# Four offset registers of the next slot tile set one at a time instead of together, and the choice of experts stored tile by tile

## The chip, the cores and the metric

The kernel runs on one core of a Trainium2 chip. The metric is device time in microseconds (us); a run is one execution of the whole program. Five engines work side by side: TensorE (PE; its weight loads are listed apart as PEld), VectorE (DVE), ScalarE (ACT), GpSimd (POOL) and SyncE (SP), which only issues DMAs and waits here. Every engine has a sequencer that takes its instructions in order, carries out register instructions itself and hands matmuls and the like on.

## The reference

A graph layer with eight edge types is followed by a mixture of experts, both added to their input:

```python
x = x + relu(einsum(mean over (node, type) of layernorm(x)[src], W) + layernorm(x) @ W_root + bias)
logits = layernorm(x) @ Wr + br
top_p, top_idx = top_k(softmax(logits), 2); weights = top_p / top_p.sum()
xe = layernorm(x) * ln_g[e] + ln_b[e]
h = gelu(xe @ W1[e] + b1[e]); y = h @ W2[e] + b2[e]
x = x + sum over the two chosen experts of weight * y
```

There are 3125 nodes of 256 features, 50000 edges, 8 experts and a hidden width of 1024.

## The kernel before

The program has four stages, each with a block of instructions for every engine. The first multiplies the normalized nodes with all eight edge weights and stores the table of products; the second gathers its rows for the edges and sums them by node (until about 656 us); the third normalizes again, computes the logits, chooses two experts for each token and sorts the tokens into slots (656 to 717 us); the fourth runs the experts. The change touches the third and the fourth.

**The choice (third stage).** Nodes lie in NT = 25 tiles of 128 rows, and there are NX = 8 experts. On DVE `choose` (L1134) ends with `chosen` (L1151), one value for each node and expert: 1 where the expert was chosen. TensorE multiplies it with two constant matrices (L1071, L1072), which counts the chosen in a tile and those further down in the tile. DVE then takes running sums over the tiles of each expert (L1172 and on), so both products are wanted expert by expert, 25 tiles side by side. `chosen` is stored in that order, `[NX, NT]`, while DVE computes tile by tile; so DVE writes it in steps of NT. What follows on DVE, up to the lists of slots from which the first rows are gathered (L1269), is one chain.

**The experts (fourth stage).** The tokens of an expert fill slot tiles of 128, ST = 56 in all. For each slot tile `s` POOL gathers the rows, PE transposes them (`turn`, p_x, L1329), DVE and ACT apply the expert's norm and split the values in a high and a low half of 16 bits (xe_h, xe_l). PE then computes the hidden values in HC = 8 chunks of 128 (`up`, p_h, L1352: six matmuls a chunk). After chunks 3 and 7 a half of the tile is handed to ACT, which applies gelu and makes h_h (L1314), and to DVE, which makes h_l (L1431) and with it raises the semaphore `h_ready`. The second product (`down`, p_y, L1362 and L1364: one matmul of 512 and one of 256 columns a chunk) runs one tile later.

The order on PE is written out in `tick` (L1369). In a tick of tile `s` each chunk `hc` is `up` of tile `s` and `down` of tile `s - 1`; ahead of chunk 2 the rows of tile `s + 1` are transposed. There are two waits for `h_ready` in a tick:

- `down` of chunk 0 waits for `2 * s + 1`, the first half of the tile before (L1360, counted for tile `s - 1` there),
- `up` of chunk 4 waits for `2 * s`, the second half of the tile before (L1348), since it writes over the same accumulators.

Which expert a slot tile belongs to is known on the chip alone, so PE reads the weights at an offset in a register. `find_expert` (L1335) unpacks the expert of the next tile: a shift, a mask and two products, all four behind chunk 5 (`HC - 3`). Each address of a matmul is again computed from that offset: the program contains, ahead of each three matmuls of `up` and ahead of each `down`, one fused register instruction (shown as ISA) with three results, and ahead of the third matmul of `up` a single one (REGISTER_ALU). The compiler fuses neighbouring products and additions, also those of `find_expert` with the address that follows.

Of the kernel before, what the change touches and what calls it, by code (L numbers as in the profile page):

```python
# [31 lines left out]
F32, F16 = mybir.dt.float32, mybir.dt.float16  # L32
I32, U32 = mybir.dt.int32, mybir.dt.uint32
ALU = mybir.AluOpType
# [10 lines left out]
def ceil_div(a, b):  # L45
    return -(-a // b)


def wait_from_first(eng, sem, value):

    if not (isinstance(value, int) and value <= 0):
        eng.wait_ge(sem, value)


def build(nc, a, out):
    N, D = a["x"].shape
    E = a["src"].shape[0]
    R = a["L0_gnn_W"].shape[0]
    NX = a["L0_ffn_Wr"].shape[1]
    H = a["L0_ffn_W1"].shape[2]  # L60
    NT = ceil_div(N, P)
# [3 lines left out]
    KC = D // P  # L65
    HC = H // P
# [13 lines left out]
    with ExitStack() as whole:  # L80
        def sem(name):
            return whole.enter_context(nc.semaphore(name))

        def sb(name, shape, dt, ctx=whole):
            return ctx.enter_context(nc.sbuf_tensor(name, shape, dt))

        def ps(name, ctx, shape=(P, 512), dt=F32):
            return ctx.enter_context(nc.psum_tensor(name, list(shape), dt))
# [46 lines left out]
        with ExitStack() as s2:  # L135
# [25 lines left out]
            shift = [sb(f"shift1{g}", [P, b - f], F32, s2) for g, (f, b) in enumerate(X_GROUPS)]  # L161
# [738 lines left out]
        PACK, BITS = 7, 3  # L900
# [3 lines left out]
        with ExitStack() as s4:  # L904

            def arr(name, shape, dt=F32):
                return sb(name, [P] + list(shape), dt, s4)
# [6 lines left out]
            shift, rstd = arr("shift", [2, TG]), arr("rstd4", [2, NT])  # L914
            iota_e, trash = arr("iota_e", [NX]), arr("trash", [1])
            later_h, ones_h = arr("later_h", [P], F16), arr("ones_h", [P], F16)
            not_first = arr("not_first", [NX, NT])
            valid, far, tok_c = (arr(n, [NT]) for n in ("valid", "far", "tok_c"))
            hot_k = x_first_f[:, 0:2 * NT * NX].rearrange("p (k t e) -> p k t e", k=2, e=NX)
            top = [arr(f"top{k}", [NT]) for k in range(2)]  # L920
            rest, both, gate = (x_first_f[:, (2 + n) * NT * NX:(3 + n) * NT * NX].rearrange("p (t e) -> p t e", e=NX) for n in range(3))
            assert 5 * NT * NX <= TG * D
            which, gap, ratio, one_more = (arr(n, [NT]) for n in ("which", "gap", "ratio", "one_more"))
            wk = arr("wk", [2, NT])
            chosen = arr("chosen", [NX, NT], F16)
            rounded, tiles_f, begin_e = (arr(n, [NX]) for n in ("rounded", "tiles_f", "begin_e"))
            where = arr("where", [2, NT])
            scaled, slot_no, slot_tile, slot_row = (arr(n, [2, NT]) for n in ("scaled", "slot_no", "slot_tile", "slot_row"))
# [15 lines left out]
            p_later, p_tot, p_slot = ps("p_later", s4), ps("p_tot", s4), ps("p_slot", s4)  # L944
# [6 lines left out]
            chosen_ready, ranks_ready = sem("chosen_ready"), sem("ranks_ready")  # L951
            tile_hots, row_hots, token_hots, hots_used = sem("tile_hots"), sem("row_hots"), sem("token_hots"), sem("hots_used")
            with nc.Block() as block:  # L953
# [89 lines left out]
                @block.tensor  # L1043
                def _(pe):
                    def turn(n):
                        pe.wait_ge(x1_ready, n // TG + 1)
                        wait_from_first(pe, kept, n - 1)
                        for c in range(KC):
                            mm = pe.transpose(p_turn[n % 2][:, c * P:(c + 1) * P], acc[:, n, c * P:(c + 1) * P], ident[:])
                        mm.then_inc(turned, 1)  # L1050

                    pe.wait_ge(rows_loaded, 32)
                    for c in range(KC):
                        mm = pe.matmul(p_colsum[:, 0:NX], ones[:], wr[:, c, :], start=(c == 0), stop=(c == KC - 1))
                    mm.then_inc(colsum_made, 1)
                    turn(0)
                    for n in range(NT):
                        if n + 1 < NT:
                            turn(n + 1)
                        if n == 0:  # L1060
                            pe.wait_ge(wr_ready, 1)
                        pe.wait_ge(kept, n + 1)
                        for c in range(KC):
                            mm = pe.matmul(p_logit[:, n * NX:(n + 1) * NX], x1_t[:, n % 4, c * P:(c + 1) * P],
                                           wr_c[:, c, :], start=(c == 0), stop=(c == KC - 1))
                        mm.then_inc(tile_logit, 1)

                    pe.wait_ge(iotas_ready, 5)
                    pe.wait_ge(chosen_ready, 1)
                    flat = chosen[:].rearrange("p e t -> p (e t)")  # L1070
                    pe.matmul(p_tot[:, 0:NT * NX], ones_h[:], flat, start=True, stop=True)  # L1071
                    pe.matmul(p_later[:, 0:NT * NX], later_h[:], flat, start=True, stop=True).then_inc(ranks_ready, 1)  # L1072

                    for u in range(2 * NG):
                        pe.wait_ge(token_hots, u + 1)
                        pe.wait_ge(row_hots, u + 1)
                        for t in range(TG):
                            mm = pe.matmul(p_slot[:, 0:2 * ST], row_hot[:, u % 2, t, :],
                                           slot_hot[:, u % 2, t, :, :].rearrange("p a s -> p (a s)"),
                                           start=(u + t == 0), stop=(u == 2 * NG - 1 and t == TG - 1))  # L1080
                        mm.then_inc(hots_used, 1)

                @block.vector
                def _(dve):
                    V = nc.vector
# [48 lines left out]
                    def choose():  # L1134
                        n, at = NT, slice(0, NT)

                        def per_tile(ap):
                            return ap.unsqueeze(2).to_broadcast([P, n, NX])

                        experts = iota_e[:].unsqueeze(1).to_broadcast([P, n, NX])  # L1140
                        for k, source in enumerate((logits, rest)):
                            link(dve, V.tensor_reduce(top[k][:, at], source[:, at, :], AX.X, ALU.max))
                            link(dve, V.tensor_tensor(lower_than[:, at, :], source[:, at, :], per_tile(top[k][:, at]), ALU.is_lt))
                            link(dve, V.scalar_tensor_tensor(cand[:, at, :], lower_than[:, at, :], 99.0, experts, ALU.mult, ALU.add))
                            link(dve, V.tensor_reduce(which[:, at], cand[:, at, :], AX.X, ALU.min))
                            link(dve, V.tensor_tensor(hot_k[:, k, at, :], experts, per_tile(which[:, at]), ALU.is_equal))
                            if k == 0:
                                link(dve, V.scalar_tensor_tensor(rest[:, at, :], hot_k[:, 0, at, :], -1.0e30, logits[:, at, :],
                                                                 ALU.mult, ALU.add))
                        link(dve, V.tensor_tensor(both[:, at, :], hot_k[:, 0, at, :], hot_k[:, 1, at, :], ALU.add))  # L1150
                        return V.tensor_tensor(chosen[:, :, at].rearrange("p e t -> p t e"), both[:, at, :], per_tile(valid[:, at]),  # L1151
                                               ALU.mult)

                    residual(0)
# [16 lines left out]
                    flat = NT * NX  # L1171
# [43 lines left out]
        with ExitStack() as s5:  # L1215
# [39 lines left out]
            def exists(s):  # L1255
                return not isinstance(s, int) or 0 <= s < ST
# [67 lines left out]
            def expert_stage_tensor(pe):  # L1324
# [7 lines left out]
                w1_at = [pe.alloc_register(f"w1_at{k}") for k in range(2)]  # L1332
                w2_at = [pe.alloc_register(f"w2_at{k}") for k in range(2)]

                def find_expert(packs, s):  # L1335

                    if exists(s):
                        shift = BITS * (s % PACK)
                        pe.reg_alu(w1_at[s % 2], packs[s // PACK], shift, ALU.arith_shift_right)
                        pe.reg_alu(w1_at[s % 2], w1_at[s % 2], NX - 1, ALU.bitwise_and)  # L1340
                        pe.reg_alu(w2_at[s % 2], w1_at[s % 2], HC * 2 * D, ALU.mult)
                        pe.reg_alu(w1_at[s % 2], w1_at[s % 2], KC * H, ALU.mult)

                def up(s, par, w1_now, hc):

# [23 lines left out]
                def tick(s, half, par):  # L1369
                    w1_now = pe.snap(w1_at[par], min_val=0, max_val=(NX - 1) * KC * H)  # L1370
                    w2_now = pe.snap(w2_at[1 - par], min_val=0, max_val=(NX - 1) * HC * 2 * D) if s > 0 else None
                    pe.wait_ge(xe_ready, s + 1)
                    for hc in range(HC):
                        if hc == HALF // 2:
                            turn(s + 1, half + par, 1 - par)
                        up(s, par, w1_now, hc)
                        if s > 0:
                            down(s - 1, 1 - par, w2_now, hc)
                        if hc == HC - 3:
                            find_expert(packs, s + 1)  # L1380

                pe.wait_ge(packs_ready, 1)
                packs = packs_of(ENG.PE)
                find_expert(packs, 0)
                turn(0, 0, 0)
                for s in range(ST):
                    tick(s, s // 2, s % 2)
# [95 lines left out]
```

## Time and profile before

| | |
|---|---|
| median of 3 runs | 1053.79 us (1053.47 to 1054.06) |
| the profiled execution | 1053.61 us |
| its span, first to last instruction | 1052.3 us |
| PE busy | 837.3 us (80%), 5571 matmuls |
| DVE busy | 693.5 us (66%) |
| POOL busy | 534.5 us (51%) |
| ACT busy | 396.1 us (38%) |
| p_h, three groups of L1352 | 176.7, 176.4 and 176.4 us, 896 each |
| p_y, L1362 and L1364 | 170.4 and 122.1 us, 448 each |

Busy times are taken over the whole span, in which each stage has another engine in front. Matmuls overlap each other, so busy time of PE is not the time in which its work would fit; starts of neighbouring matmuls tell more. Register instructions are not counted as busy and have no rows: they show only as time between rows. The time of a run is 1.3 us longer than the span of the profiled one.

### The profile page before, as it was taken

Reading aid. Unit: us, or ns where it says so; the run is one execution under the profiler, and the core shown is the slowest. Engines: PE = TensorE matmul, PEld = TensorE weight load, DVE = VectorE, ACT = ScalarE, POOL = GpSimd, SP = SyncE. Lnnn points to the kernel's source line nnn. Section 1 sums busy time; section 2 is a strip of 40 time slices with the busy share of each in tenths; the row PEclk is TensorE's granted clock in tenths of the full one; section 3 lists DMA queues with packets and bytes.
Section 4 is the critical chain, followed back from the end, with each engine's and each line's share of the span. In section 5 each row is a group of like instructions: output and inputs, shape, how many; then the busy total and the mean of one; then the engine's idle time right before and its main releaser. Section 6 shows DMA issues by size and latency. Waiting matters only on the chain. (4 is left out here: it accounts for less than half of the span.)

```text
span 1052.3 us, 21295 instructions
## 1 busy us (share of the span) xinstructions
PE 837.3 (80%) x5571; PEld 564.9 (54%) x5571; DVE 693.5 (66%) x1825; ACT 396.1 (38%) x988; POOL 534.5 (51%) x560
## 2 busy tenths in 40 slices
PE   5999987767667766767666666935999999999997
PEld 2544444544334433444443334924777777777775
DVE  4886836766666666676676566885666666666664
ACT  4444431112212222121220000654666666666664
POOL 2200007777777777777777776001444444444442
PEclk9999998986776678676787878556999999999999
DMA  7754454454555545455444333840233233232332
GB/s 234 270 193 181 180 195 135 144 144 144 155 146 145 154 146 152 146 151 148 146 145 130 106 104 87 262 131 27 43 53 50 47 53 48 48 53 46 51 51 29
DMA packets 71835, 128.15 MB, mean 122 GB/s; under 512 B 14262, under 2 KB 46798, under 8 KB 71598
## 3 DMA queue, kind: packets, MB, share of 16 engines
q0 software_dynamic: 29520, 66.19, 26.1%
q1 hardware_dynamic: 27534, 42.96, 11.7%
q10 hardware_dynamic: 14672, 17.63, 5.5%
q8 instruction: 58, 0.95, 0.4%
q14 instruction: 51, 0.42, 0.1%
HBM read 86.80 MB, written 39.94 MB: 120 GB/s over the span
## 5 line engine op out<-in xcount | busy, mean ns | idle before, releaser
L786 POOL DMA_INDIRECT gathered<-y_table,pair_table x391 | 373.7, 956 | 245.4 <-POOLq L231 126.5
L841 PE MATMUL p_sum<-gathered,hot_w 128*128 x830 | 317.1, 530 | 159.7 <-SPq L777 153.7
L841 PEld LDWEIGHTS p_sum<-gathered,hot_w 128*128 128x128 f32 x830 | 193.7, 258 | 278.4 <-issue 251.1
L865 DVE TENSOR_TENSOR acc<-p_sum,acc 128x256 f32 x415 | 175.9, 424 | 167.1 <-PE p_sum L841 160.2
L1352 PE MATMUL p_h<-xe_h,w1h 128*128 128x128 f16 x896 | 176.7, 221 | 2.2 <-DVE xe_l L1409 2.2
L1352 PE MATMUL p_h<-xe_h,w1l 128*128 128x128 f16 x896 | 176.4, 220 | 0.0
L1352 PE MATMUL p_h<-xe_l,w1h 128*128 128x128 f16 x896 | 176.4, 221 | 0.0
L1362 PE MATMUL p_y<-w,h_h 128*128 x448 | 170.4, 381 | 1.5 <-DVE h_l L1431 1.4
L1281 POOL DMA_INDIRECT out<-y,slot_add x56 | 88.6, 1582 | 160.9 <-PE p_x L1329 135.6
L1305 ACT ACTIVATE h<-p_h,params 128x128 f32<-128x128 f32 x448 | 128.3, 368 | 108.5 <-PE p_h L1352 107.4
L851 DVE TENSOR_SCALAR hot_w<-iota_row,pair_table 128x128 f32<-128x128 f32 x415 | 152.2, 368 | 2.8 <-PEq L231 2.8
L350 PE MATMUL p_y<-wgh,w1h 128*128 128x512 f16 x400 | 126.2, 383 | 1.4 <-DVE w1h L504 1.4
L1364 PE MATMUL p_y<-w,h_l 128*128 x448 | 122.1, 273 | 0.0
L1352 PEld LDWEIGHTS p_h<-xe_h,w1h 128*128 x896 | 88.1, 98 | 52.4 <-issue 7.8
L1269 POOL DMA_INDIRECT rows<-xn_table,slot_read x56 | 55.8, 996 | 85.2 <-POOLq L953 57.8
L1431 DVE TENSOR_TENSOR h_l<-h,h_h 128x512 f16<-128x512 f32 x112 | 77.5, 692 | 20.6 <-ACT h_h L1314 15.2
L1352 PEld LDWEIGHTS p_h<-xe_l,w1h 128*128 x896 | 88.5, 99 | 4.6
L1352 PEld LDWEIGHTS p_h<-xe_h,w1l 128*128 x896 | 88.3, 99 | 0.3
L808 ACT ACTIVATE w<-x_first 128x512 f16<-128x512 f32 x32 | 20.2, 630 | 165.7 <-DVE w L869 158.7
L350 PE MATMUL p_y<-wgl,w1h 128*128 128x512 f16 x200 | 76.6, 383 | 0.0
L808 ACT ACTIVATE w1h<-x_first 128x512 f16<-128x512 f32 x32 | 20.1, 629 | 144.7 <-DVE w1l L869 136.8
L1314 ACT ACTIVATE h_h<-h 128x512 f16<-128x512 f32 x112 | 71.3, 637 | 1.8
(239 smaller groups left out, 893.2 us busy)
## 6 DMA issues: line engine op xcount, KB each, us to landing
y_table<-ystage SPq DMA_DIRECT2D x48, 512.0 KB, 2.6
x_first<-in_L_ffn_W ACTq DMA_DIRECT2D x64, 256.0 KB, 3.0
gathered<-y_table,pair_table POOLq DMA_INDIRECT x391, 2.8
out<-acc SPq DMA_DIRECT2D x5, 640.0 KB
xn_table<-xn SPq DMA_DIRECT2D x5, 640.0 KB, 3.9
wg<-in_L_gnn_W SPq DMA_DIRECT2D x8, 256.0 KB, 6.3
x_in<-in_x SPq DMA_DIRECT2D x3, 640.0 KB, 5.4
w1h<-in_x SPq DMA_DIRECT2D x1, 1280.0 KB
```

The source lines that it names most:

```text
L350: mm = pe.matmul(o, xt[:, t, xp, c * P:(c + 1) * P], wp[:, c, piece(q)], start=(n == 0), stop=(n == len(terms) - 1))
L786: pool.indirect_dma_start(out=gathered[:, (t + 1) % RING, :], out_offset=None, in_=y_table[:, :], in_offset=bass.IndirectOffsetOnAxis(ap=r ...
L841: pe.matmul(p_sum[p % SUMS][:, 0:D], hot_w[:, p % HOTS, :], gathered[:, ds(need[p % UNROLL] % RING, 1), :].rearrange("p a d -> p (a d)"), ...
L851: V.tensor_scalar(hot_w[:, p % HOTS, :], iota_row[:], dst_rel[:, p:p + 1], weight[:, p:p + 1], ALU.is_equal, ALU.mult).then_inc(hots_weigh ...
L865: V.tensor_tensor(here, p_sum[p % SUMS][:, 0:D], here, ALU.add).then_inc(added, 1)
L1281: pool.indirect_dma_start(out=out[:, :], out_offset=bass.IndirectOffsetOnAxis(ap=slot_add[:, s:s + 1], axis=0), in_=y[:, par, :], in_offse ...
L1305: ins = nc.scalar.activation(h32[:, k, q * P:(q + 1) * P], p_h[k][:, q * P:(q + 1) * P], ACT.Gelu, bias=params[:, ds(expert * HC + (B10 + ...
L1314: nc.scalar.activation(h_h[:, par, k * HALF * P:(k + 1) * HALF * P], h32[:, k, :], ACT.Copy).then_inc(h_hi, 1)
L1352: mm = pe.matmul(p_h[k][:, q * P:(q + 1) * P], wp[:, at], xp[:, par, c, :], start=(c + n == 0), stop=(c == KC - 1 and n == 2))
L1362: pe.matmul(p_y[par][:, 0:2 * D], h_h[:, par, hc * P:(hc + 1) * P], w2_f[:, ds(at, 2 * D)], start=(hc == 0), stop=False)
L1364: mm = pe.matmul(p_y[par][:, 0:D], h_l[:, par, hc * P:(hc + 1) * P], w2_f[:, ds(at, D)], start=False, stop=(hc == HC - 1))
L1431: V.tensor_tensor(h_l[:, par, at], h32[:, k, :], h_h[:, par, at], ALU.subtract).then_inc(h_ready, 1)
```

## The change

`find_expert` takes a step, and `tick` calls it behind chunks 1, 3, 4 and 5 with one step each: shift, mask, offset for W2, offset for W1. The register instructions are the same four, with the same results. In the third stage `chosen` becomes `[NT, NX]`: DVE writes it in the order in which it computes, and PE's two matmuls read it expert by expert, in steps of NX = 8 elements of two bytes.

```diff
-            chosen = arr("chosen", [NX, NT], F16)
+            chosen = arr("chosen", [NT, NX], F16)
...
-                    flat = chosen[:].rearrange("p e t -> p (e t)")
-                    pe.matmul(p_tot[:, 0:NT * NX], ones_h[:], flat, start=True, stop=True)
-                    pe.matmul(p_later[:, 0:NT * NX], later_h[:], flat, start=True, stop=True).then_inc(ranks_ready, 1)
+                    by_expert = chosen[:].rearrange("p t e -> p e t")
+                    pe.matmul(p_tot[:, 0:NT * NX], ones_h[:], by_expert, start=True, stop=True)
+                    pe.matmul(p_later[:, 0:NT * NX], later_h[:], by_expert, start=True, stop=True).then_inc(ranks_ready, 1)
...
-                        return V.tensor_tensor(chosen[:, :, at].rearrange("p e t -> p t e"), both[:, at, :], per_tile(valid[:, at]),
+                        return V.tensor_tensor(chosen[:, at, :], both[:, at, :], per_tile(valid[:, at]),
                                                ALU.mult)
...
-                def find_expert(packs, s):
+                def find_expert(s, step):
 
+                    at, shift = s % 2, BITS * (s % PACK)
                     if exists(s):
-                        shift = BITS * (s % PACK)
-                        pe.reg_alu(w1_at[s % 2], packs[s // PACK], shift, ALU.arith_shift_right)
-                        pe.reg_alu(w1_at[s % 2], w1_at[s % 2], NX - 1, ALU.bitwise_and)
-                        pe.reg_alu(w2_at[s % 2], w1_at[s % 2], HC * 2 * D, ALU.mult)
-                        pe.reg_alu(w1_at[s % 2], w1_at[s % 2], KC * H, ALU.mult)
+                        if step == 0:
+                            pe.reg_alu(w1_at[at], packs[s // PACK], shift, ALU.arith_shift_right)
+                        if step == 1:
+                            pe.reg_alu(w1_at[at], w1_at[at], NX - 1, ALU.bitwise_and)
+                        if step == 2:
+                            pe.reg_alu(w2_at[at], w1_at[at], HC * 2 * D, ALU.mult)
+                        if step == 3:
+                            pe.reg_alu(w1_at[at], w1_at[at], KC * H, ALU.mult)
...
-                        if hc == HC - 3:
-                            find_expert(packs, s + 1)
+                        if hc in (1, 3, 4, 5):
+                            find_expert(s + 1, (1, 3, 4, 5).index(hc))
...
-                find_expert(packs, 0)
+                for step in range(4):
+                    find_expert(0, step)
```

Line numbers of the fourth stage grow by 1 to 5: shift, mask and the two products are L1340, L1342, L1344 and L1346 in the changed kernel, p_h is L1356, p_y L1366 and L1368.

On PE, between chunk 5 and chunk 6 of any tick, the program before has this order; REGISTER_ALU is a single register instruction, ISA a fused one:

```order
L1362 ISA
L1362 MATMUL p_y<-w,h_h 128x512
L1364 MATMUL p_y<-w,h_l 128x256
L1339 REGISTER_ALU
L1340 REGISTER_ALU
L1341 ISA
L1352 MATMUL p_h<-xe_h,w1h 128x128
L1352 MATMUL p_h<-xe_l,w1h 128x128
L1352 REGISTER_ALU
L1352 MATMUL p_h<-xe_h,w1l 128x128
```

Shift and mask stand alone; the two products are in one fused instruction with the address that chunk 6 needs first (its line is that of the first product).

On PE, the changed program has this at the end of chunk 3 and the start of chunk 4, and the mask stands ahead of the fused instruction with the wait:

```order
L1366 ISA
L1366 MATMUL p_y<-w,h_h 128x512
L1368 MATMUL p_y<-w,h_l 128x256
L1342 REGISTER_ALU
L1356 ISA [waits h_ready]
L1356 MATMUL p_h<-xe_h,w1h 128x128
```

The same place before has no L1340 there; the shift has moved in the same way to the end of chunk 1, ahead of the two transposes p_x.

On PE, at the end of chunk 5 the changed program has:

```order
L1366 ISA
L1366 MATMUL p_y<-w,h_h 128x512
L1368 MATMUL p_y<-w,h_l 128x256
L1346 ISA
L1356 MATMUL p_h<-xe_h,w1h 128x128
L1356 MATMUL p_h<-xe_l,w1h 128x128
```

Only the last product is left, fused with the address; the one before it stands in the same way (L1344) at the end of chunk 4. The number of instructions in a tick is as before.

## Rows read from the trace of the kernel before

**Rows 1.** The chain of work that ended last, shares of the span by engine.
```profile
PE 30%; DMA 1%; issue 0%; DVE 0%; ACT 0%; POOL 0%; ACTq 0%; DVEq 0%; POOLq 0%
```

**Rows 2.** Timeline of PE, expert stage, p_x: start us, us, engine, line, operation.
```profile
731.54 0.27 PE L1329 MATMUL p_x<-ident,rows 128*128 128x128 f32 x1
...
975.04 0.27 PE L1329 MATMUL p_x<-ident,rows 128*128 128x128 f32 x1
...
980.79 0.27 PE L1329 MATMUL p_x<-ident,rows 128*128 128x128 f32 x1
...
986.29 0.27 PE L1329 MATMUL p_x<-ident,rows 128*128 128x128 f32 x1
...
1031.80 0.27 PE L1329 MATMUL p_x<-ident,rows 128*128 128x128 f32 x1
```

**Rows 3.** Timeline of PE, p_y around chunk 6, first and last of 54 tiles.
```profile
734.29 0.27 PE L1364 MATMUL p_y<-w,h_l 128*128 x1
...
734.73 0.38 PE L1362 MATMUL p_y<-w,h_h 128*128 x1
...
1034.55 0.27 PE L1364 MATMUL p_y<-w,h_l 128*128 x1
...
1035.05 0.39 PE L1362 MATMUL p_y<-w,h_h 128*128 x1
```

**Rows 4.** Timeline of weight loads (PEld), chunk 6 of one tile.
```profile
904.63 0.10 PEld L1352 LDWEIGHTS p_h<-xe_h,w1h 128*128 x1
904.65 0.10 PEld L1352 LDWEIGHTS p_h<-xe_l,w1h 128*128 x1
904.72 0.10 PEld L1352 LDWEIGHTS p_h<-xe_h,w1l 128*128 x1
904.87 0.10 PEld L1362 LDWEIGHTS p_y<-w,h_h 128*128 128x128 f16 x1
```

**Rows 5.** Timelines of DVE, PEld, PE: h_l, chunk 4, chunk 6; two tiles.
```profile
981.06 0.69 DVE L1431 TENSOR_TENSOR h_l<-h,h_h 128x512 f16<-128x512 f32 x1 [0.22 <-ACT h_h L1314]
...
982.22 0.10 PEld L1352 LDWEIGHTS p_h<-xe_h,w1h 128*128 x1
...
983.54 0.27 PE L1364 MATMUL p_y<-w,h_l 128*128 x1
...
983.99 0.38 PE L1362 MATMUL p_y<-w,h_h 128*128 x1
...
986.79 0.69 DVE L1431 TENSOR_TENSOR h_l<-h,h_h 128x512 f16<-128x512 f32 x1 [0.23 <-ACT h_h L1314]
...
987.72 0.10 PEld L1352 LDWEIGHTS p_h<-xe_h,w1h 128*128 x1
...
989.04 0.27 PE L1364 MATMUL p_y<-w,h_l 128*128 x1
...
989.69 0.39 PE L1362 MATMUL p_y<-w,h_h 128*128 x1
```

**Rows 6.** Timelines of DVE and PEld: h_l and p_y's load in chunk 0.
```profile
984.45 0.69 DVE L1431 TENSOR_TENSOR h_l<-h,h_h 128x512 f16<-128x512 f32 x1
...
985.27 0.10 PEld L1362 LDWEIGHTS p_y<-w,h_h 128*128 128x128 f16 x1
```

**Rows 7.** Timeline of DVE, the choice of experts and what follows it.
```profile
693.58 0.37 DVE L1150 TENSOR_TENSOR x_first<-x_first 128x200 f32<-128x200 f32 x1
693.98 1.05 DVE L1151 TENSOR_TENSOR chosen<-x_first,valid 128x200 f16<-128x200 f32 x1
...
695.71 0.57 DVE L1172 TENSOR_TENSOR_SCAN x_in<-not_first,p_tot 128x200 f32<-128x200 f32 x1 [0.66 <-PE p_later L1072]
...
697.81 1.00 DVE L1181 TENSOR_TENSOR x_in<-x_in,x_first 128x400 f32<-128x400 f32 x1
```

**Rows 8.** Timelines of DVE and PEld: chunk 0 behind p_x of 975.04.
```profile
978.97 0.69 DVE L1431 TENSOR_TENSOR h_l<-h,h_h 128x512 f16<-128x512 f32 x1
...
979.79 0.10 PEld L1362 LDWEIGHTS p_y<-w,h_h 128*128 128x128 f16 x1 [0.22 <-issue]
```

## The prediction

> **What bounds the kernel now.** I began with the chain of work that ended last [rows 1]: 30% of the span, some 316 us, is TensorE work followed back from the end, and DVE, ACT and POOL have about nothing of it. So in the expert stage TensorE sets the pace, and anything that makes it wait counts in full. Next I read the timeline of TensorE alone and took the start of the transposes p_x of each slot tile [rows 2]; one such start to the next is one tile (chunks 2 to 7 and then 0 and 1 of the next tick). From 731.54 to 1031.80 there are 54 starts, 53 tiles: 300.26 / 53 = 5.665 us each. The tile that begins at 980.79 takes 5.50 and has no gap in it, so 5.50 is what the matmuls need, and a mean tile loses 0.165 us, 53 of them 8.7 us. The sum over the gaps shows where: of 0.165, chunk 6 has 0.108, chunk 0 has 0.035, all others some 0.03.
>
> Chunk 6 is the one behind the four register instructions. [Rows 3] has it in the first and in the last of the 54 tiles (from the last p_y of chunk 5 to the first p_y of chunk 6: 0.44 and 0.50; without a loss 0.44 to 0.45). Over all 54 the loss there sums to 5.8 us: 8 tiles lose 0.03 or less, 17 tiles 0.04 to 0.09 (1.16 us together), 29 tiles 0.10 or more, 0.24 at most.
>
> Why does it lose there? The weight loads tell. In chunk 6 of one tile [rows 4] the loads come late, so their starts are the pace at which PE's sequencer gives instructions out: 0.02 from load to load with nothing between, 0.07 with a register instruction between (so 0.05 for it), 0.15 with a fused one (0.13). A chunk has three fused, two single register instructions and three plain steps: 3 x 0.15 + 2 x 0.07 + 3 x 0.02 = 0.65 us, against the 0.66 in which TensorE works a chunk off (in the first tile of [rows 5] two chunks lie between chunk 4's load at 982.22 and the last p_y of chunk 5 at 983.54). The sequencer thus hardly gains on TensorE; its lead comes from p_x, for which no address is computed and which takes the rest of the tile, 5.50 - 8 x 0.66 = 0.22 us.
>
> The lead is then taken away. The fused instruction of chunk 4 waits for h_ready, the second half of the tile before. Compare two tiles that follow each other [rows 5]. In the first, DVE's h_l ended at 981.75 (981.06 + 0.69) and chunk 4's first load started 0.47 later, at 982.22; chunk 6 lost nothing (983.54 to 983.99, 0.45). In the second, h_l ended at 987.48, the load started 0.24 later, and chunk 6 took 0.65 (989.04 to 989.69), a loss of 0.20. The shortest time from such an end to the load that waited for it is 0.13, from 985.14 to 985.27 [rows 6], the semaphore and the fused instruction. So at chunk 4 the sequencer can be at most 0.11 ahead in the second tile, 0.34 in the first. Over the 54 tiles it goes the same way: with 0.24 to 0.27 from h_l to the load chunk 6 loses 0.08 to 0.22, at 0.37 and above at most 0.03. Whatever the sequencer does **before** chunk 4's wait is free, as it would only wait longer; whatever it does **between** this wait and chunk 6 is paid, once the lead of 0.1 is spent.
>
> **The change, part by part.** (1) The shift and the mask, two register instructions, leave the end of chunk 5. The shift now stands behind chunk 1 and ahead of p_x; there p_x gives the sequencer 0.22, so its 0.05 is covered. The mask stands behind chunk 3, right ahead of the instruction that waits; it runs while h_l is still being made, covered by that wait. If those covers were gone, each costs 0.05 a tile, what it costs now. Both together take 2 x 0.05 = 0.10 out of the stretch that is paid. A tile gains that, or its whole loss where that is smaller: 29 x 0.10 + 1.16 for the 17 tiles, and next to nothing for the 8: 2.9 + 1.16 = **4.1 us**.
>
> (2) The two products are fused with the address computation that follows, before in one instruction of five results, now in two of four, at chunks 5 and 6. Both are behind the wait in either order, so I put the move at nothing; the ends are a gain of what chunk 6 still loses after step 1 (5.8 - 4.1 = 1.7 us, if chunk 5 has room for one), and nothing on the other side, since the count of register operations between wait and chunk 6 doesn't grow.
>
> (3) Transposes, matmuls, DMAs and the other engines keep their order in the expert stage. No wait is added. What is late next is chunk 0's p_y, which waits for h_l of the first half: in the tile without loss it comes 0.13 behind h_l's end [rows 6], and that tile still takes 5.50. So this wait lets tiles come down to 5.50, with about 0.03 to spare.
>
> (4) DVE's last step of the choice writes its 200 values in order and no longer in steps of 25. It takes 1.05 us, while the step before it, as many elements written in order, takes 0.37 [rows 7]: 0.68 less. It is on the path: the scan that follows on DVE waits for the two matmuls that read the choice (0.66 idle), and everything up to the first gather hangs on that scan.
>
> (5) In return those two matmuls read the choice in steps of eight elements, 400 reads in all. No row shows TensorE reading in steps. Lower bound: nothing. Upper bound: what the stepped write costs DVE, 0.68 / 200 = 3.4 ns an element, 1.36 us. Nearest is a stepped read on DVE: 400 elements in 1.00 us, against at most 2 x 0.37 for as many in order [rows 7], 0.65 ns each, 0.26 us. I take 0.26: (4) and (5) give 0.42 less; ends 0.68 less and 0.68 more. The Trainium skill (Advanced Engine Details and Errata, section SBUF Cachelines) says that an access to another 16-byte line each time pays a penalty; these reads step by 16 bytes, so by it lower bound 0 is out, and the sum stays.
>
> **Sum:** 4.1 + 0.42 = 4.5 us less. The profiled execution took 1053.61 (span 1052.3 and 1.3 around it), so 1049.1 there; the median of the runs, 1053.79, is 0.18 above it: **1049.3**. Ends of this case: all of chunk 6's loss and 0.68 (6.5 less: 1047.3); the register instruction at 0.035 for the rounding of the rows (3.2) and TensorE's dearest reads (2.5 less: 1051.3).
>
> **Rivals.** *No change from the registers.* The sequencer issues as many instructions a tile as before. If its own total set the tile, it would not matter where they stand. For it: 0.65 against 0.66 a chunk is close. Against: the tile of 5.50 issues the same instructions. Only the 0.42 is left: 1053.4. The Trainium skill (Advanced Engine Details and Errata, section Engine Queue Depths) gives TensorE a queue of 64 instructions; by that a burst of four would be hidden already, and the time comes out here. The late loads of [rows 4] speak against it.
>
> *Only one of the two is hidden.* If the sequencer reaches the mask only when h_l is already done, its 0.05 is paid behind chunk 3 as it was behind chunk 5. A tile then gains 0.05 or its smaller loss, 2.3 us in all, with 0.42: 1051.1. Against it: in the second tile of [rows 5] the loads show the sequencer held to the wait.
>
> *Slower: chunk 0's wait takes over.* In the tile from 975.04, 5.75 long [rows 2], h_l of the first half ended at 979.66, 4.62 behind p_x where it is 4.35 in the next tile; p_y's load followed 0.13 later, at 979.79 [rows 8], and chunk 0 lost 0.22. Three of 54 tiles have an h_l later than 4.36. If shorter tiles brought DVE and ACT to that in every tile, chunk 0 would lose 0.22 where it loses 0.035: 54 x 0.185 = 10.0 more, less 4.5: 1059.3. It decides where chunk 0's mean loss has grown by (4.5 + 2.1) / 54 = 0.12, to 0.16 us; from there the kernel is over 2.1 us slower. Against it: h_l hangs on chunk 3's end through ACT, and nothing that the change moves lies between the two.
>
> **How the numbers follow.** A measurement of this kernel can tell about 0.2%, 2.1 us, from no change. Forecast 0.74, one hidden 0.08, no change 0.13, chunk 0's wait 0.05. Forecast and one hidden lie below 1051.7, but for 0.01: faster 0.81. No change and that 0.01: 0.14. Slower 0.05. The range takes in the forecast's ends and the case with one hidden, from 1047.2 to 1052.0; no change and slower stay out, 0.18 together.
>
> **What would show it.** Right: mean tile near 5.58; chunk 6's loss down from 0.108 to some 0.03, with perhaps 0.01 to 0.02 new in chunk 5; chunks 2 to 4 and 0 as they are; h_l to chunk 4's load still 0.24 to 0.3 in most tiles; the choice at 0.37 and its two matmuls within 0.3 us longer together. Wrong: chunk 6 without a loss but 0.1 more in chunk 0 (its wait took over); 0.05 new at chunk 4 (the mask is paid); chunk 6 as before (the registers were not its cause).

## The result, and the profile after

The changed kernel takes 1045.87 us (median of 4 runs, 1044.62 to 1047.11), the kernel before 1053.63 beside it (4 runs, 1053.02 to 1054.06): a ratio of 0.993, 95% interval 0.9918 to 0.9942. That is 7.8 us less. The forecast was 4.5 less, and its far end 6.5: the direction is right, the size lies outside the range.

The chain of work that ended last, of the changed kernel, by engine and by line:

```profile
PE 30%; DMA 1%; issue 0%; DVE 0%; POOL 0%; ACT 0%; DVEq 0%; POOLq 0%
PE p_h L1356 15%; PE p_y L1366 9%; PE p_y L1368 5%; PE p_x L1329 1%; DMA out<-y,slot_add 0%; DMA rows<-xn_table,slot_read 0%; POOL out L1281 0%; DVE xe L1408 0%; DVE y_lo L1423 0%; DVE xe_l L1414 0%; DVE y L1427 0%; ACT xe_h L1298 0%; DVE y L1431 0%; DVE gate_now L1406 0%; DVEq L1406 0%
```

As before [rows 1], TensorE sets the pace. The timeline of TensorE has p_x of the first and the last of the same 54 starts (x2: the two transposes are drawn together):

```profile
732.42 0.38 PE L1329 MATMUL p_x<-ident,rows 128*128 128x128 f32 x2
...
1025.36 0.38 PE L1329 MATMUL p_x<-ident,rows 128*128 128x128 f32 x2
```

(1025.36 - 732.42) / 53 = 5.527 us a tile, where [rows 2] gave 5.665: 0.138 less, 7.3 us over 53 tiles. From the first of these starts to the end of the span it is 313.4 us (1045.8 - 732.42), before 320.8 (1052.3 - 731.54): 7.4 less. So nearly the whole gain is in the expert stage. The profiled execution itself took 1047.11, 6.5 less than that of before, since its first p_x comes 0.9 later; that start varies between 729.7 and 732.4 over the kernels below.

Where in the tile? The table sums the time over 5.50 by chunk, a mean over the tiles of the profiled execution. Chunks 1, 3 and 4, left out, lose at most 0.01 in any kernel. The first two rows are the two kernels, the others the experiments, each to be told; the kernel before ran beside each of them, with medians of 1051.89 to 1053.93. Kernels with one run are compared by the mean tile.

| | us, median (runs) | mean tile | chunk 2 | 5 | 6 | 7 | 0 |
|---|---|---|---|---|---|---|---|
| before | 1053.63 (4) | 5.665 | 0.000 | 0.002 | 0.111 | 0.013 | 0.036 |
| changed | 1045.87 (4) | 5.527 | -0.002 | 0.006 | 0.003 | 0.001 | 0.014 |
| wait later | 1044.73 (4) | 5.516 | 0.001 | 0.001 | 0.001 | 0.001 | 0.013 |
| all late | 1051.3 (10) | 5.609 | -0.002 | 0.008 | 0.012 | 0.006 | 0.089 |
| products together | 1046.07 (4) | 5.526 | -0.005 | 0.002 | 0.002 | 0.001 | 0.016 |
| registers alone | 1046.16 (4) | 5.527 | -0.001 | 0.005 | 0.002 | 0.002 | 0.015 |
| four more | 1062.49 (1) | 5.852 | -0.001 | 0.003 | 0.299 | 0.012 | 0.030 |
| four more, apart | 1063.7 (1) | 5.854 | -0.001 | 0.003 | 0.306 | 0.011 | 0.029 |
| two more | 1051.38 (1) | 5.658 | -0.005 | 0.002 | 0.101 | 0.012 | 0.033 |
| eight more | 1083.01 (1) | 6.237 | 0.001 | 0.002 | 0.684 | 0.015 | 0.029 |
| four between matmuls | 1065.28 (1) | 5.893 | -0.006 | 0.001 | 0.337 | 0.013 | 0.041 |
| all behind chunk 1 | 1048.41 (1) | 5.576 | 0.040 | 0.005 | 0.002 | 0.001 | 0.013 |
| both | 1043.73 (4) | 5.515 | 0.000 | 0.001 | 0.000 | 0.002 | 0.014 |

Chunk 6, which lost 0.111, loses nothing; and chunk 0 and chunk 7, which the forecast left alone, lose 0.034 less together. One tile shows it, in the timelines of DVE, PEld and PE of the changed kernel (h_l, chunk 4's first load, chunk 6, then chunk 0's wait, and the two p_x around):

```profile
837.43 0.38 PE L1329 MATMUL p_x<-ident,rows 128*128 128x128 f32 x2
...
837.92 0.69 DVE L1436 TENSOR_TENSOR h_l<-h,h_h 128x512 f16<-128x512 f32 x1 [0.23 <-ACT h_h L1314]
...
838.86 0.10 PEld L1356 LDWEIGHTS p_h<-xe_h,w1h 128*128 x1
...
840.18 0.27 PE L1368 MATMUL p_y<-w,h_l 128*128 x1
...
840.62 0.38 PE L1366 MATMUL p_y<-w,h_h 128*128 x1
...
841.08 0.69 DVE L1436 TENSOR_TENSOR h_l<-h,h_h 128x512 f16<-128x512 f32 x1
...
841.90 0.10 PEld L1366 LDWEIGHTS p_y<-w,h_h 128*128 128x128 f16 x1
...
842.93 0.38 PE L1329 MATMUL p_x<-ident,rows 128*128 128x128 f32 x2
```

h_l ended at 838.61 and chunk 4's load started 0.25 later: as short a lead as in the second tile of [rows 5], which lost 0.20 in chunk 6. Here chunk 6 takes 0.44 (840.18 to 840.62), without a loss, and the tile 5.50. In chunk 0 the load comes 0.13 behind h_l (841.77 to 841.90): that wait is now the one that holds PE's sequencer. Of 53 tiles 34 have at most 0.16 there, before it were 5; but TensorE is still busy then, and no time is lost, except in three tiles with a late h_l (told below).

The choice, in the timeline of DVE of the changed kernel:

```profile
694.79 0.37 DVE L1150 TENSOR_TENSOR x_first<-x_first 128x200 f32<-128x200 f32 x1
695.19 0.37 DVE L1151 TENSOR_TENSOR chosen<-x_first,valid 128x200 f16<-128x200 f32 x1
...
696.61 0.57 DVE L1172 TENSOR_TENSOR_SCAN x_in<-not_first,p_tot 128x200 f32<-128x200 f32 x1 [0.95 <-PE p_later L1072]
```

and its two matmuls, in the timeline of TensorE of the changed kernel, and then of the kernel before:

```profile
695.70 0.51 PE L1071 MATMUL p_tot<-chosen,ones_h 128*128 128x200 f16 x1 [6.22 <-DVE chosen L1151]
696.04 0.53 PE L1072 MATMUL p_later<-chosen,later_h 128*128 128x200 f16 x1
```

```profile
695.18 0.33 PE L1071 MATMUL p_tot<-chosen,ones_h 128*128 128x200 f16 x1 [6.91 <-DVE chosen L1151]
695.30 0.37 PE L1072 MATMUL p_later<-chosen,later_h 128*128 128x200 f16 x1
```

The choice takes 0.37 instead of 1.05. The second matmul starts 0.34 behind the first instead of 0.12, and DVE then waits 0.95 instead of 0.66. The granted clock of TensorE is 0.50 here in both kernels, the lower of its levels (1.2 GHz). From the start of the choice to the scan it is 1.42 us, before 1.73 [rows 7]: 0.31 less.

### The profile page after: what moved, and what is told of

The parts are those of the page before. It is cut to its first block and busy times, and to the rows that moved or that the text cites. A ratio compares the mean times of both kernels' runs of the same rounds, so it can differ in the third digit from the quotient of the medians.

```text
span 1045.8 us, 21295 instructions
## 1 busy us (share of the span) xinstructions
PE 828.3 (79%) x5571; PEld 563.8 (54%) x5571; DVE 693.3 (66%) x1825; ACT 396.0 (38%) x988; POOL 535.6 (51%) x560
## 5 line engine op out<-in xcount | busy, mean ns | idle before, releaser
L1356 PE MATMUL p_h<-xe_h,w1h 128*128 128x128 f16 x896 | 175.3, 221 | 2.2 <-DVE xe_l L1414 2.2
L1356 PE MATMUL p_h<-xe_l,w1h 128*128 128x128 f16 x896 | 175.2, 221 | 0.0
L1356 PE MATMUL p_h<-xe_h,w1l 128*128 128x128 f16 x896 | 175.2, 221 | 0.0
L1366 PE MATMUL p_y<-w,h_h 128*128 x448 | 169.7, 380 | 1.4 <-DVE h_l L1436 1.2
L1368 PE MATMUL p_y<-w,h_l 128*128 x448 | 122.1, 273 | 0.0
L1356 PEld LDWEIGHTS p_h<-xe_h,w1h 128*128 x896 | 88.4, 99 | 48.3 <-issue 2.8
L1356 PEld LDWEIGHTS p_h<-xe_l,w1h 128*128 x896 | 88.5, 99 | 5.0
L1356 PEld LDWEIGHTS p_h<-xe_h,w1l 128*128 x896 | 88.6, 99 | 0.1
L433 ACT ACTIVATE ystage<-p_y 128x512 f32<-128x512 f32 x75 | 44.4, 597 | 73.3 <-PE p_y L350 69.9
```

Of the source, the lines that this page charges most:

```text
L1356: mm = pe.matmul(p_h[k][:, q * P:(q + 1) * P], wp[:, at], xp[:, par, c, :], start=(c + n == 0), stop=(c == KC - 1 and n == 2))
L1366: pe.matmul(p_y[par][:, 0:2 * D], h_h[:, par, hc * P:(hc + 1) * P], w2_f[:, ds(at, 2 * D)], start=(hc == 0), stop=False)
L1368: mm = pe.matmul(p_y[par][:, 0:D], h_l[:, par, hc * P:(hc + 1) * P], w2_f[:, ds(at, D)], start=False, stop=(hc == HC - 1))
```

## The experiments

Two theories stood against each other after the result. By the first, **the lead**: what the sequencer does between chunk 4's wait and chunk 6 is paid once its lead is used up, so either the register instructions or the wait may be moved. By the second, **the fused instruction**: two products and an address in one instruction are dear, and splitting them brought the gain. And the size was open: a shift and a mask at 0.05 each could not account for chunk 6's whole loss.

**Wait later.** The kernel before, with all four register instructions where they were. p_h gets a second buffer, so that chunk 4 needs no wait; it moves to chunk 4's p_y.

```diff
-            p_h = [ps(f"p_h{k}", s5) for k in range(2)]
+            p_h = [[ps(f"p_h{k}{n}", s5) for n in range(2)] for k in range(2)]
...
-                    if hc == HALF:
-                        wait_from_first(pe, h_ready, 2 * s)
...
+                    if hc == HALF:
+                        pe.wait_ge(h_ready, 2 * s + 2)
```

> The kernel before with the accumulators of the hidden values doubled by tile, so that the wait of chunk 4 for h_ready moves from its first matmul to its p_y, 0.33 us later; the four register instructions stay together behind chunk 5. Theory lead (the sequencer's lead is cut at chunk 4's wait, and the burst then costs what the lead no longer covers): the lead grows by up to 0.33, chunk 6 loses almost nothing, a tile takes 5.52 to 5.56 instead of 5.665, 1046 to 1048 us. Rival chain (four register instructions in a row, each on the result of the one ahead, cost more than any lead covers, wherever the wait is): chunk 6 still loses about 0.1, tile 5.62 to 5.67, 1051 to 1054 us.

It took 1044.73 us (4 runs, 1043.73 to 1045.47), a ratio of 0.9916 (0.99 to 0.9933) to the kernel before. From its timelines of TensorE, DVE and PEld, one tile with a short time from h_l to chunk 4's load, and the first and last p_x:

```profile
731.11 0.38 PE L1329 MATMUL p_x<-ident,rows 128*128 128x128 f32 x2
...
957.58 0.69 DVE L1431 TENSOR_TENSOR h_l<-h,h_h 128x512 f16<-128x512 f32 x1 [0.22 <-ACT h_h L1314]
...
958.52 0.10 PEld L1350 LDWEIGHTS p_h<-xe_h,w1h 128*128 x1
...
958.91 0.10 PEld L1362 LDWEIGHTS p_y<-w,h_h 128*128 128x128 f16 x1
...
959.84 0.27 PE L1364 MATMUL p_y<-w,h_l 128*128 x1
...
960.28 0.38 PE L1362 MATMUL p_y<-w,h_h 128*128 x1
...
1023.44 0.38 PE L1329 MATMUL p_x<-ident,rows 128*128 128x128 f32 x2
```

h_l ended at 958.27. The instruction that now waits for it starts its load at 958.91, 0.64 later, so this wait holds nothing up; in no tile from the third on is it less than 0.41. Chunk 6, with shift, mask and products still ahead of it, takes 0.44: no loss. The tile is 5.516, less than in the changed kernel. This speaks for the lead: no register instruction was moved or split, and the loss went all the same. It also speaks against a price of the row itself, the rival of the expectation: the four still stand in a row.

**All late.** The changed kernel with its four steps behind chunks 4, 5, 6 and 7, so split as in the change, but all behind the wait.

```diff
-                        if hc in (1, 3, 4, 5):
-                            find_expert(s + 1, (1, 3, 4, 5).index(hc))
+                        for step, behind in enumerate((4, 5, 6, 7)):
+                            if hc == behind:
+                                find_expert(s + 1, step)
```

> The changed kernel with its four steps behind chunks 4, 5, 6 and 7, one each, all of them behind chunk 4's wait. Theory lead (all that stands behind the wait is paid): the 0.2 of the four comes back spread over chunks 5 to 0, some 0.05 a chunk once the lead of 0.1 is spent, tile 5.60 to 5.64, 1050 to 1052 us. Rival chain: apart they are cheap wherever they stand, tile 5.53 to 5.55, 1046 to 1047 us.

It took 1051.3 us (10 runs, 1049.62 to 1052.47), ratio 0.998 (0.997 to 0.9989): most of the gain is gone, and the loss has moved. From its timelines of DVE, PE and PEld, the first and last p_x, and chunk 0 of one tile:

```profile
730.62 0.38 PE L1329 MATMUL p_x<-ident,rows 128*128 128x128 f32 x2
...
930.48 0.69 DVE L1437 TENSOR_TENSOR h_l<-h,h_h 128x512 f16<-128x512 f32 x1
...
930.90 0.27 PE L1368 MATMUL p_y<-w,h_l 128*128 x1
...
931.46 0.10 PEld L1366 LDWEIGHTS p_y<-w,h_h 128*128 128x128 f16 x1
931.47 0.39 PE L1366 MATMUL p_y<-w,h_h 128*128 x1
...
1027.89 0.38 PE L1329 MATMUL p_x<-ident,rows 128*128 128x128 f32 x2
```

From the last p_y of chunk 7 to the first of chunk 0 it takes 0.57 (930.90 to 931.47), a loss of 0.13. It is not the wait: h_l had ended at 931.17, and the load came 0.29 later, not 0.13 as in [rows 6]. That leaves the sequencer, which has each step's work behind it and ahead of chunk 0 one more fused instruction, in which every tick takes its two offsets (L1374 in the changed kernel); that this uses up its lead is argued, as the trace has no rows of it. Of 53 tiles some 42 lose over 0.03 there in this way. The loss was expected spread over chunks 5 to 0; of the 0.109 over 5.50, chunk 0 has 0.089. So splitting alone doesn't bring the gain; where the pieces stand does.

**Products together.** The changed kernel, steps behind chunks 1, 3, 5 and 5: shift and mask as in the change, the two products in one fused instruction of five results as before.

```diff
-                        if hc in (1, 3, 4, 5):
-                            find_expert(s + 1, (1, 3, 4, 5).index(hc))
+                        for step, behind in enumerate((1, 3, 5, 5)):
+                            if hc == behind:
+                                find_expert(s + 1, step)
```

> The changed kernel with both products behind chunk 5 again (one fused instruction of five results), shift and mask apart behind chunks 1 and 3. As I had predicted the term: only shift and mask count, chunk 6 loses about 0.03 a tile, tile 5.58, 1049 us. Rival fused (an instruction of five results is dear by itself): chunk 6 loses 0.08 or more, tile 5.62, 1051 us or more. Rival chain (shift and mask in a row with the products were dear because each waits for the result ahead): breaking the chain is enough, chunk 6 loses under 0.015, tile 5.53, 1046 us.

It took 1046.07 us (4 runs, 1045.82 to 1046.52), ratio 0.9931 (0.9914 to 0.9948), tile 5.526. That is the changed kernel's time. The fused instruction is no part of the gain. Its rival of the chain expected this time too; the kernel with four more, apart, rules that rival out below.

**Registers alone.** The changed kernel with the third stage as before (`chosen` by expert, in steps of 25).

```diff
-            chosen = arr("chosen", [NT, NX], F16)
+            chosen = arr("chosen", [NX, NT], F16)
...
-                    by_expert = chosen[:].rearrange("p t e -> p e t")
+                    flat = chosen[:].rearrange("p e t -> p (e t)")
...
-                        return V.tensor_tensor(chosen[:, at, :], both[:, at, :], per_tile(valid[:, at]),
+                        return V.tensor_tensor(chosen[:, :, at].rearrange("p e t -> p t e"), both[:, at, :], per_tile(valid[:, at]),
```

> The changed kernel with the choice stored expert by expert as before. From the two traces the order of the choice is worth 0.3 us (1.73 against 1.42 us from the start of that step to the scan): 0.3 us above the changed kernel, not to be told from it, tile 5.53. If the order of the choice had another effect further on, the time would lie over 1 us above the changed kernel's.

It took 1046.16 us (4 runs, 1045.49 to 1046.62), ratio 0.9932 (0.9916 to 0.9949), tile 5.527. The choice's 0.31, read from the rows, can't be told from no change in the time; the gain is that of the register instructions.

**Four more, and four more apart.** To size one register instruction, four masks, each on the result of the one before, go into the changed kernel ahead of the last product, behind chunk 5. A rival for the size was that each waits for the one before it; so a second kernel has four shifts there on four registers of their own. Neither alters a value.

```diff
+                        if hc == 5 and exists(s + 1):
+                            for k in range(4):
+                                pe.reg_alu(w1_at[1 - par], w1_at[1 - par], NX - 1, ALU.bitwise_and)
```

```diff
+                        if hc == 5 and exists(s + 1):
+                            for k in range(4):
+                                pe.reg_alu(zero[k], zero[k], 1, ALU.arith_shift_right)
```

> The changed kernel with four more register instructions a tile behind chunk 5, each masking the result of the one ahead (no value changes). Theory lead with 0.05 for each: 0.20 more, of which the lead covers 0 to 0.05: chunk 6 loses 0.15 to 0.20, tile 5.68 to 5.73. Theory lead with 0.07 for each (the step with the matmul in it, not the step less the matmul): chunk 6 loses 0.23 to 0.28, tile 5.76 to 5.81. Rival chain: dearer than four that don't hang on each other (next run) by 0.08 a tile or more.

> The changed kernel with four more register instructions a tile behind chunk 5, each on a register of its own (zeros, shifted; no value changes). Theory lead: as many of them, so the same loss as four in a chain, within 0.02 a tile: 0.15 to 0.20 at 0.05 each, 0.23 to 0.28 at 0.07 each. Rival chain: 0.08 a tile or more below the chain.

The tiles are 5.852 and 5.854: depending on one another costs nothing that can be seen, and four cost 0.325 a tile, at least 0.08 each, over the 0.05 of the forecast.

**Two more, eight more.** The same masks, two and eight of them, to tell the price of one from a cover that takes up the first.

```diff
+                        if hc == 5 and exists(s + 1):
+                            for k in range(2):
+                                pe.reg_alu(w1_at[1 - par], w1_at[1 - par], NX - 1, ALU.bitwise_and)
```

(with `range(8)` in the second).

> As four in a chain, with two more register instructions behind chunk 5 instead of four; as many as shift and mask are. Four cost a tile 0.325 (5.852 against 5.527). If one costs 0.08 and nothing is covered: 0.16 more, tile 5.69, near the 5.665 of the kernel before. If one costs 0.05, as I had read it, and four in a row have a fixed cost of 0.12: tile 5.75. If one costs more than 0.08 and the lead covers 0.05: tile 5.66.

> As four in a chain, with eight. The step from four to eight is the price without any cover: at 0.08 each 0.33 more, tile 6.18; at 0.05 each 0.20 more, tile 6.05; at 0.095 each with 0.05 covered 0.38 more, tile 6.23.

From the timelines of TensorE and its loads: p_x first and last, and one tile's chunk 6 (last p_y of chunk 5, first load and first p_y of chunk 6). With two more:

```profile
729.71 0.38 PE L1329 MATMUL p_x<-ident,rows 128*128 128x128 f32 x2
...
919.24 0.27 PE L1368 MATMUL p_y<-w,h_l 128*128 x1
919.33 0.10 PEld L1356 LDWEIGHTS p_h<-xe_h,w1h 128*128 x1 [0.21 <-issue]
...
919.82 0.39 PE L1366 MATMUL p_y<-w,h_h 128*128 x1
...
1029.56 0.38 PE L1329 MATMUL p_x<-ident,rows 128*128 128x128 f32 x2
```

With four in a chain:

```profile
730.34 0.38 PE L1329 MATMUL p_x<-ident,rows 128*128 128x128 f32 x2
...
773.96 0.27 PE L1368 MATMUL p_y<-w,h_l 128*128 x1
774.19 0.10 PEld L1356 LDWEIGHTS p_h<-xe_h,w1h 128*128 x1 [0.35 <-issue]
...
774.73 0.39 PE L1366 MATMUL p_y<-w,h_h 128*128 x1
...
1040.48 0.38 PE L1329 MATMUL p_x<-ident,rows 128*128 128x128 f32 x2
```

With eight:

```profile
730.36 0.38 PE L1329 MATMUL p_x<-ident,rows 128*128 128x128 f32 x2
...
957.67 0.27 PE L1368 MATMUL p_y<-w,h_l 128*128 x1
958.38 0.10 PEld L1356 LDWEIGHTS p_h<-xe_h,w1h 128*128 x1 [0.83 <-issue]
...
958.86 0.39 PE L1366 MATMUL p_y<-w,h_h 128*128 x1
...
1060.90 0.38 PE L1329 MATMUL p_x<-ident,rows 128*128 128x128 f32 x2
```

Chunk 6 of these tiles takes 0.58, 0.77 and 1.19; the mean tiles are (1029.56 - 729.71) / 53 = 5.658, (1040.48 - 730.34) / 53 = 5.852 and (1060.90 - 730.36) / 53 = 6.237. From none to two 0.065 each, from two to four 0.097 each, from four to eight 0.096 each. So each register instruction added here costs **0.097 us**, and a cover of 2 x 0.097 - 0.131 = 0.06 a tile takes up part of the first two. The kernel with two more is, in its order behind chunk 5, close to the kernel before (two single instructions and a fused one), and has its tile: 5.658 against 5.665.

**Four between matmuls.** The 0.05 of the forecast was read from single instructions that stand between two matmuls [rows 4]; those added so far stand in a row. So four of them were spread over chunk 6.

```diff
+                            if hc == 6 and n < 2 and exists(s + 1):
+                                pe.reg_alu(zero[2 * c + n], zero[2 * c + n], 1, ALU.arith_shift_right)
```

> The changed kernel with four more single register instructions a tile, not side by side behind chunk 5 but spread over chunk 6, one behind each of the first two matmuls of both threes. Two and four and eight of them behind chunk 5 gave tiles of 5.658, 5.852 and 6.237 us where none gave 5.527: 0.097 us each once a cover of 0.06 is used up. If a register instruction costs this wherever it stands: tile 5.85 us, 1063 us, as with four in a row. If the 0.05 that I read between two weight loads is right for one that stands between matmuls and only neighbouring ones cost 0.097: 5.527 + 4 x 0.05 - 0.06 = 5.67 us, about 1053 us.

The tile is (1043.18 - 730.84) / 53 = 5.893, no cheaper than in a row, rather 0.04 dearer. The timeline of PEld of this kernel, two loads of chunk 6 with two register instructions between them, and from that of TensorE the first and last p_x:

```profile
730.84 0.38 PE L1329 MATMUL p_x<-ident,rows 128*128 128x128 f32 x2
...
905.00 0.10 PEld L1356 LDWEIGHTS p_h<-xe_l,w1h 128*128 x1
905.23 0.10 PEld L1356 LDWEIGHTS p_h<-xe_h,w1l 128*128 x1
...
1043.18 0.38 PE L1329 MATMUL p_x<-ident,rows 128*128 128x128 f32 x2
```

0.23 for two and a plain step, where [rows 4] have 0.07 for one: (0.23 - 0.02) / 2 = 0.105; the median over the tiles is 0.21, so 0.095. So the distance of two loads that had one register instruction between them was too small a measure of what an added one costs. But 0.097 can't be put on the two single ones that every chunk has anyway: a chunk would then take the sequencer 0.65 + 2 x 0.047 = 0.74 by the prediction's sum, eight chunks 5.95, and tiles of 5.50 follow one another in the changed kernel.

**All behind chunk 1.** All four ahead of p_x, to see how much p_x covers.

```diff
-                        if hc in (1, 3, 4, 5):
-                            find_expert(s + 1, (1, 3, 4, 5).index(hc))
+                        for step, behind in enumerate((1, 1, 1, 1)):
+                            if hc == behind:
+                                find_expert(s + 1, step)
```

> The changed kernel with all four steps together behind chunk 1, ahead of p_x. Theory lead: the burst stands in one row as in the kernel before, but ahead of chunk 4's wait and under p_x, so it is free: tile 5.51 to 5.53, chunk 2 loses nothing. Rival (what counts is that the four don't stand in a row): chunk 2 or 3 loses 0.1, tile 5.63.

1048.41 us (1 run), tile 5.576: chunk 6 is as in the change, but chunk 2 loses 0.040 and chunk 3 0.008. It was expected to be free, so the place ahead of p_x has a bound of its own. Probably chunk 0's wait, a chunk or so earlier, leaves the sequencer with little lead there, and the 0.22 that p_x gives can't pay for all four; no run shows this apart. One instruction there, as in the change, is free.

**Both.** The changed kernel with the second buffer for p_h and the later wait.

```diff
-                    if hc == HALF:
-                        wait_from_first(pe, h_ready, 2 * s)
...
+                    if hc == HALF:
+                        pe.wait_ge(h_ready, 2 * s + 2)
```

> The changed kernel with chunk 4's wait moved to its p_y as well (accumulators of the hidden values doubled). Theory lead: chunk 6 has nothing left to lose, so the two changes don't add; tile 5.51 to 5.52 instead of 5.527, time 0.3 to 0.8 us under the changed kernel, about that of the later wait less the 0.3 of the choice: 1044 to 1046. If the two gained separately, the tile would fall towards 5.50 or under it and the time to 1043 or less.

1043.73 us (4 runs, 1043.65 to 1044.2), ratio 0.9911 (0.9894 to 0.9927), the fastest of all, though its interval overlaps with that of the change. Its tile is 5.515 against 5.516 with the later wait alone: the two cures don't add up, as they take away the same loss.

## Why the prediction was right in direction and wrong in size

- **What bounds: right.** TensorE sets the pace, chunk 6 loses behind chunk 4's wait, and work ahead of this wait is free. The later wait and the late steps show both sides of it. The rival of no change is out: the four steps were the same in every order tried, the time was not. With it falls what the prediction drew from the queue of 64 instructions that the Trainium skill (Advanced Engine Details and Errata, section Engine Queue Depths) gives TensorE, that a burst of four would be hidden: four more cost 0.325 a tile.
- **Step 1, shift and mask: the first failure, a term mis-sized.** The forecast priced a register instruction at 0.05, from the distance of two loads [rows 4], and let a tile gain 0.10 at most: 4.1 us. Two, four and eight more put an added one at 0.097, so that the two that left are worth 0.19 where no lead covers them, close to the largest losses of single tiles (0.20 in the second tile of [rows 5], 0.24 at most). So chunk 6 got back its whole loss, not two thirds: from 0.111 to 0.003, 5.7 us over 53 tiles.
- **Step 2, the products at nothing: right**, by the kernel with the products together.
- **Step 3, chunk 0 and the others as they are: the second failure.** Chunk 0 gained 0.022 and chunk 7 0.012, 1.8 us over 53 tiles. Before, some 14 tiles lost over 0.03 in chunk 0 although h_l had ended well before (a load more than 0.16 behind it), 1.5 us with the smaller ones, so it was not the wait. By the table the loss goes with that of chunk 6: chunk 0 loses 0.013 to 0.016 in every kernel in which chunk 6 loses 0.003 or less, and 0.029 to 0.041 where it loses 0.1 or more. The likely reason is the sequencer again, which a chunk 6 that loses leaves without a lead, and which then has the tick's own fused instruction ahead of chunk 0. That step is argued: tile by tile the two losses don't go together (the tiles that lose most in chunk 6 lose little in chunk 0, and eight more instructions, with 0.684 lost in chunk 6, leave chunk 0 at 0.029). In the changed kernel the tiles with a load so far behind h_l lose 0.13 us together. What is left there, 0.56 us, is nearly all in three tiles with a late h_l, of the kind of [rows 8]; the same three lost 0.31 before, and the kernel with the later wait has them too. In the one of [rows 8] ACT starts its first gelu 0.78 behind the start of chunk 3's last matmul, where it is 0.50 in the next tile, and it is the same in the changed kernel; why is open.
- **The sum of the stage.** 0.108 + 0.012 + 0.022 = 0.142 less in chunks 6, 7 and 0, and 0.004 more in chunk 5: 0.138, the 7.3 us of the mean tiles.
- **Steps 4 and 5, the choice.** 0.68 less on DVE is as forecast. The stepped reads were put at 0.26 and cost 0.68 - 0.31 = 0.37. That stepping costs something agrees with the Trainium skill (Advanced Engine Details and Errata, section SBUF Cachelines); it gave no size. The net 0.31 is too small for the measured times to confirm.
- **Chunk 0's wait takes over: it did, at little cost.** It now holds the sequencer in most tiles, and three of them lose 0.25 us more by it, but chunk 0's mean loss fell, to 0.014, far from the 0.16 at which that rival would have decided. **Only one hidden** is out with the gain.
- **The range.** Its lower end held all of chunk 6's loss and 0.68 for the choice, 6.5 us. What it lacked was the 1.8 us of chunks 7 and 0, which went together with chunk 6's loss.

## What to carry to other kernels

Where a sequencer's lead over its engine is short, look for the instruction that takes the lead away, a wait on another engine, and put register work ahead of it, not all in one place (four behind chunk 1 lost 0.04 a tile in chunk 2); moving the wait to a later instruction does the same and needs no reordering, only a buffer. Price a register instruction by adding some and taking the slope from four to eight, not from the distance of two loads nor from the first few, of which a cover takes a part. And when a loss is taken away, count what the stages behind it lose for want of the same lead.

## What was not expected of the hardware

- One single register instruction added on TensorE's sequencer costs 0.097 us a tile once the lead is used up, chained or independent (5.852 and 5.854), and no less between matmuls (5.893). Two loads with one such instruction between them can still stand 0.07 apart [rows 4], and the two single ones of every chunk can't cost 0.097 each, as tiles of 5.50 show. Why the two prices differ was not settled.
- A matmul of 200 columns that reads two-byte values in steps of 16 bytes is followed by the next after 0.34 us, where it was 0.12 with the values side by side, both at a granted clock of 0.50. DVE's write of 200 two-byte values in steps of 50 bytes took 1.05 us, side by side 0.37.
